# A decoder layer on one core: scan items cut in halves, the feed-forward's front moved into the attention loop, and the q projection moved ahead of the output projection

## The chip, the cores and the metric

One core of one Trainium2 chip runs the whole program. The time is device microseconds of one execution, the median over the runs. The engines are TensorE (PE, matmuls and transposes), VectorE (DVE), ScalarE (ACT), GpSimd (POOL) and the SyncE queue (SP), which issues most of the DMAs. Each runs its own list of instructions strictly in order and waits on semaphores.

## The reference

For x of 4 sequences of 256 tokens by 256 channels, all in float32:

```
x = x + attention(layernorm(x))      # 32 heads of 64, 8 K/V heads, rotary, causal
x = x + ssm(ctx_1024, z=layernorm(x))
x = x + ffn(layernorm(x))            # 704 hidden, int32 weights: (w - 128) * scale
```

The state space part computes a projection of the context, a causal convolution of 4 taps, u = silu(...), delta = softplus(...), and then for each of 16 states n the recurrence

```
state = state * exp(delta * A[:, n]) + (delta * u) * B[n]
y    += state * C[n]
y     = (y + D * u) * silu(z)
```

over 256 steps of each of the 4 sequences and 256 channels. The scan does not depend on x, only the last line does.

## The kernel before

**Units.** The attention is cut into 32 units (UNITS): unit u is sequence u // 8 and K/V head u % 8, with its 4 query heads. The loop runs from -2 to 31, and every engine has its own function `unit(u)` that writes down, by hand, what it does in that turn. The work of one unit is spread over several turns:

- TensorE, in this order: first transposes of the probabilities of unit u (`transpose_p`, L1160), the scores of unit u + 2 (`scores`, L1135, with the causal mask as a matmul, L1139), the two other groups of transposes, now and then another fill (below), the output projection of unit u - 2 (`out_project`, L1205), the spreading of the inverse row sums of unit u (`replicate`, L1171), the values of unit u (`values`, L1186 and L1190), and the q projection of unit u + 4 (`fill`, L1116).
- VectorE: the products of the rotary embedding of q of unit u + 3 (`rope`, L754), reciprocals (L773), the negative maxima of unit u + 2 (`negmax`, L765), the drive of a scan item (L835), the rotary products of K where there is one (L756), its scan (L843), the scaling of unit u's heads by the inverse row sums (`scale_attn`, L872), the item's product with C (L849), and after that any further item of the unit.
- ScalarE: the copies of the transposed probabilities (L543), exponentials of unit u + 2 for heads 0 and 1 (L536), copies of V or x where there are any (L516, L523), the copy of the spread row sums (`copy_rep`, L550), the widening of the next ones (L557), the exponentials for heads 2 and 3, and the decays of the scan items (L569), the first item's between the first two copies.
- GpSimd: the sums of the rotary embedding (L432) and, for the items of the turn before, a DMA that adds the item into y in SBUF (`add_y`, L443 and L450).
- SP: the K rows are moved into their slots (`move_k`, L302, four DMAs for each of four units), the rows of B and C are broadcast (`load_bc`, L309, and `load_bc_b`, L316), two for each state once the item that used the buffer is done.

**Fills and banks.** What TensorE projects is called a fill. K for a group of four units is filled in units 0, 4, ..., 24, V in units 2, 6, ..., 26, and the normalised x of the next sequence is transposed in units 3, 11 and 19 (`mid_fill`, L54). All of these and q share PSUM bank 0 of `ps_p`: `fill` waits (L1083 to L1088) until VectorE or ScalarE has read what was there before. The output projection adds up in bank 1. The scores have one buffer, `ps_s`: `scores(u)` waits for all exponentials of the unit before it (L1129).

**Scan items.** State n of channel half e is item v = 2n + e. The first 20 are whole, 1024 tokens, one in each of units 3 to 22. Items 20 to 31 are cut in halves of 512 tokens: first halves, two per unit, in units 23 to 28, second halves, 3, 3 and 2, in units 29 to 31, and four more in the feed-forward of the first sequence. `state` and `decay` have one buffer per e; halves use its two halves by turns (`region`, L105).

**The end.** After unit 31 come, per sequence, gating by silu(z), four transposes, the second sum and its statistics, the normalised x2, gate and up matmuls (L1309), the hidden product (L1021) and the down matmuls (L1324), with the result written by L1027 on VectorE.

## Time and profile before

| | us |
|---|---|
| median of 3 runs | 461.94 (459.89 to 463.06) |
| the profiled execution | 460.07 |
| its span, first to last instruction | 458.0 |
| TensorE matmuls busy | 401.3 (88%) |
| VectorE busy | 350.8 (77%) |
| ScalarE busy | 273.5 (60%) |
| GpSimd busy | 114.8 (25%) |
| mean granted TensorE clock | 0.946 of 2.4 GHz |

The span is shorter than the execution by what lies around the first and the last instruction. Busy shares are means over the start, the loop (from about 40 to 380 us) and the feed-forward (from about 380 us on). In the timeline a unit of the loop can be told by its scores, one row of L1135 with x32 in it.

### The profile page before, as it was taken

The numbers are of one execution on the slowest core, as the hardware profiler recorded it, in microseconds if no ns is written. First come the engines' busy times: TensorE is split into PE (matmuls) and PEld (weight loads), VectorE is DVE, ScalarE is ACT, GpSimd is POOL, SyncE is SP. The second block draws the span as 40 slices with busy tenths as digits, with TensorE's granted clock in tenths as the row PEclk, the third lists the DMA queues.
The fourth block names the chain that finished last, engine by engine and source line by source line (L and its number), as shares of the span: only waits on it lengthen the run. The fifth ranks groups of instructions, "written<-read, shape, count | busy, mean of one in ns | idle before, by whom it ended". The sixth has DMA issues, their size and how long they took to land.

```text
span 458.0 us, 8690 instructions
## 1 busy us (share of the span) xinstructions
PE 401.3 (88%) x3188; PEld 319.2 (70%) x3188; DVE 350.8 (77%) x448; ACT 273.5 (60%) x789; POOL 114.8 (25%) x122
## 2 busy tenths in 40 slices
PE   5969989799999999999999999884995765778996
PEld 3754677688888888888888888763884543556774
DVE  3785667998899999899998987828687878685431
ACT  3274996577767787776777877652666860314220
POOL 3421211151143214115322411422015223220000
PEclk9989999999999999999999999995897979597999
DMA  8858530157946865763674476373344485220000
GB/s 174 162 101 236 147 86 1 61 123 140 315 104 134 223 148 100 174 160 64 159 209 78 104 165 148 72 154 97 64 77 83 77 190 108 52 46 24 24 23 23
DMA packets 51385, 53.00 MB, mean 116 GB/s; under 512 B 29992, under 2 KB 35312, under 8 KB 51344
## 3 DMA queue, kind: packets, MB, share of 16 engines
q1 hardware_dynamic: 42976, 34.74, 29.5%
q0 software_dynamic: 6336, 16.78, 20.2%
q10 hardware_dynamic: 2032, 0.94, 0.8%
q8 instruction: 25, 0.41, 0.4%
q14 instruction: 16, 0.13, 0.1%
HBM read 26.36 MB, written 1.18 MB: 60 GB/s over the span
## 4 chain that ended last, share of the span: by engine, by line
PE 52%; issue 17%; DVE 12%; ACT 8%; POOL 5%; DMA 3%; SPq 2%; DVEq 0%; ACTq 0%; POOLq 0%
PE ps_p L1116 10%; PE ps_p L1205 7%; PE ps_s L1135 6%; PE ps_s L1309 5%; PE ps_r L1160 4%; PE ps_p L1324 4%; PE ps_r L1186 4%; ACT prob L536 3%; PE ps_p L1109 2%; PE ps_s L1139 2%; SPq L302 2%; DVE state L843 2%; DVE nmax L765 2%; PE ps_r L1171 2%; PE ps_r L1190 2%
## 5 line engine op out<-in xcount | busy, mean ns | idle before, releaser
L536 ACT ACTIVATE prob<-ps_s,nmax 128x256 f32<-128x256 f32 (+1 forms) x256 | 104.7, 431 | 31.8 <-DVE nmax L765 31.7
L432 POOL TENSOR_TENSOR rq<-tmp 128x512 f32<-128x512 f32 x32 | 41.5, 1298 | 197.8 <-DVE tmp L754 197.6
L543 ACT ACTIVATE scr<-ps_r 128x512 f32<-128x512 f32 x96 | 54.1, 596 | 50.6 <-PE ps_r L1160 50.3
L1160 PE MATMUL ps_r<-ident,prob 128*128 128x128 f32 x384 | 55.7, 281 | 18.4 <-ACT scr L543 8.4
L765 DVE TENSOR_REDUCE nmax<-ps_s 128x4 f32<-128x1024 f32 x64 | 57.9, 946 | 16.3 <-PE ps_s L1139 16.3
L1116 PE MATMUL ps_p<-xt_all,wq 128*128 128x256 f32 x256 | 64.3, 394 | 0.0
L1205 PE MATMUL ps_p<-wo,attn_t 128*128 128x256 f32 x256 | 63.6, 393 | 0.0
L1160 PEld LDWEIGHTS ps_r<-ident,prob 128*128 128x128 f32 x384 | 46.2, 145 | 24.6 <-ACT scr L543 9.4
L843 DVE TENSOR_TENSOR_SCAN state<-decay,state 128x1024 f32<-128x1024 f32 (+1 forms) x32 | 60.5, 1890 | 2.6 <-ACT decay L569 1.7
L1135 PE MATMUL ps_s<-kt,rq 32*128 32x128 f32 (+1 forms) x1024 | 53.2, 343 | 6.1 <-ACT prob L536 4.6
L536 ACT ACTIVATION_READ_ACCUMULATOR prob<-ps_s,nmax 128x1 f32 x256 | 55.4, 217 | 0.0
L1135 PEld LDWEIGHTS ps_s<-kt,rq 32*128 32x128 f32 x1024 | 45.5, 191 | 13.8 <-issue 10.9
L1116 PEld LDWEIGHTS ps_p<-xt_all,wq 128*128 128x128 f32 x256 | 46.9, 192 | 10.8 <-issue 5.2
L1205 PEld LDWEIGHTS ps_p<-wo,attn_t 128*128 128x128 f32 x256 | 49.3, 199 | 6.6 <-issue 0.2
L835 DVE TENSOR_TENSOR state<-du,bc 128x512 f32<-128x512 f32 (+1 forms) x44 | 40.7, 924 | 11.7 <-DMA bc<-bc_scratch 10.4
L849 DVE TENSOR_TENSOR state<-state,bc 128x512 f32<-128x512 f32 (+1 forms) x44 | 42.8, 974 | 0.5
L754 DVE TENSOR_TENSOR tmp<-ps_p,tab 128x1024 f32<-128x1024 f32 x32 | 38.9, 1215 | 2.9 <-PE ps_p L1116 2.7
L1186 PE MATMUL ps_r<-scr,vv 128*64 128x256 f32 x256 | 40.1, 392 | 0.0
L872 DVE TENSOR_TENSOR attn_t<-ps_r,scr 128x512 f32<-128x512 f32 x32 | 21.8, 680 | 23.0 <-PE ps_r L1190 19.3
L569 ACT ACTIVATE decay<-delta,a_neg 128x1020 f32<-128x1020 f32 (+1 forms) x32 | 31.6, 988 | 12.6 <-DVE state L843 6.4
L682 ACT ACTIVATE kt<-ps_s,sgu 128x256 f32<-128x256 f32 (+1 forms) x24 | 11.4, 473 | 32.2 <-PE ps_s L1309 31.7
L550 ACT ACTIVATE scr<-ps_r 128x512 f32<-128x512 f32 x32 | 19.4, 606 | 16.5 <-PE ps_r L1171 16.5
...
## 6 DMA issues: line engine op xcount, KB each, us to landing
...
bc<-bc_scratch SPq DMA_DIRECT2D x24, 256.0 KB, 4.4
y<-state POOLq DMA_DIRECT2D x24, 256.0 KB, 3.9
...
xs<-x SPq DMA_DIRECT2D x4, 256.0 KB, 3.4
```

Of the source, the lines that this page charges most:

```text
L432: nc.gpsimd.tensor_tensor(o, tmp[:, r % 2, 0, :].rearrange("p (c s) -> p c s", c=2), tmp[:, r % 2, 1, :].rearrange("p (c s) -> p c s", c=2 ...
L536: nc.scalar.activation(prob[:, r, h, lo:hi], ps_s[:, h, lo:hi], ACT.Exp, bias=nmax[:, r, t, h:h + 1], accum_out=rsum[:, r, t, h:h + 1]).th ...
L543: nc.scalar.activation(pt[:, f, :], ps_r[:, f % 2, :], ACT.Copy).then_inc(pt_copied, 1)
L765: nc.vector.tensor_reduce(nmax[:, r, t, :], ps_s[:, :, a:z], AX.X, ALU.max, negate=True).then_inc(nmax_done, 1)
L835: nc.vector.tensor_tensor(state[:, e, region(i)], du[:, e, lo:hi], bc[:, n % 2, 0, lo:hi], ALU.mult).then_inc(drive_done, 1)
L843: nc.vector.tensor_tensor_scan(s_i, decay_of(i), s_i, 0.0, ALU.mult, ALU.add).then_inc(decay_free, 1)
L849: nc.vector.tensor_tensor(s_i, s_i, bc[:, (v // 2) % 2, 1, lo:hi], ALU.mult).then_inc(hc_done, 1)
L1116: last = nc.tensor.matmul(o, lhs, xt, start=(k == 0), stop=(k == KT - 1))
L1135: nc.tensor.matmul(ps_s[:, h, lo:lo + keys], rq[a:z, r, c, t * P:(t + 1) * P], kt[a:z, u % RING, c, 0:keys], start=(t == 1 and c == 0), st ...
L1160: last = nc.tensor.transpose(ps_r[:, f % 2, k * P:(k + 1) * P], src, ident[:])
L1186: last = nc.tensor.matmul(o[:, pair * S:(pair + 1) * S], v, pt[:, pair, odd * S:(odd + 1) * S], start=True, stop=False)
L1205: last = nc.tensor.matmul(ps_p[:, 1, t * HID:(t + 1) * HID], attn_t[:, u % 4, k, t * P:(t + 1) * P], wo[:, 2 * g + k, :], start=(g == 0 an ...
```

## The change

Six edits, one per part:

1. **Items.** `scan_items` writes a new list. Units 3 to 22 get items 0 to 22: in units 6, 8, 12, 14, 18 and 20 three half items' worth of work, elsewhere two, so that six items are cut between two units. First halves of items 23 to 31 are in units 23 to 26 (2, 3, 2, 2), second halves in units 27 to 31 (2, 2, 2, 2, 1). No item is left for the feed-forward. `earlier` works out for each item which adds to y must have landed before its part of the state is written again.
2. **SP.** In each turn the broadcasts of B and C are issued ahead of the K moves, and the four moves of a group are split between two turns, two and two.
3. **ScalarE for VectorE.** The layer norm of sequences 1 to 3 and the dequantisation of gate and up weights are ScalarE activations at the end of its turns; GpSimd works out the factor they need.
4. **Statistics.** Those of the first sequence are taken in unit 26 and those of the two next in unit 29 instead of all three in unit 27; the first silu(z) moves from unit 30 to 29.
5. **The front of the feed-forward.** Gating of sequence 0 is in unit 30, its normalised x2 and the first gate and up tiles in unit 31, its down projection right behind.
6. **q.** From unit 0 on, TensorE projects q of unit u + 4 right after the other fill, ahead of output projection, spreading and values.

TensorE in unit 8, before (L1116 with wk is K's fill, with wq q's; L1205 the output projection, L1171 the spreading, L1186 and L1190 the values):

```order
L1116 MATMUL ps_p<-xt_all,wk 128x256 [waits xt_sb,rope_mul]
L1116 MATMUL ps_p<-xt_all,wk 128x256 x3
L1205 MATMUL ps_p<-wo,attn_t 128x256 [waits attn_copied]
L1205 MATMUL ps_p<-wo,attn_t 128x256 x3
L1171 MATMUL ps_r<-ident,scr 128x128 [waits pt_copied,wide_done]
L1171 MATMUL ps_r<-ident,scr 128x128 x3
L1186 MATMUL ps_r<-scr,vv 64x256 [waits pt_copied,v_copied]
L1186 MATMUL ps_r<-scr,vv 64x256
L1190 MATMUL ps_r<-scr,vv 64x128 x2
L1186 MATMUL ps_r<-scr,vv 64x256 x2
L1190 MATMUL ps_r<-scr,vv 64x128 x2
L1116 MATMUL ps_p<-xt_all,wq 128x256 [waits xt_sb,rope_mul]
```

and with the change (the same steps are L1185, L1274, L1240, L1255 and L1259):

```order
L1185 MATMUL ps_p<-xt_all,wk 128x256 [waits xt_sb,rope_mul]
L1185 MATMUL ps_p<-xt_all,wk 128x256 x3
L1185 MATMUL ps_p<-xt_all,wq 128x256 [waits xt_sb,rope_mul]
L1185 MATMUL ps_p<-xt_all,wq 128x256 x3
L1274 MATMUL ps_p<-wo,attn_t 128x256 [waits attn_copied]
L1274 MATMUL ps_p<-wo,attn_t 128x256 x3
L1240 MATMUL ps_r<-ident,scr 128x128 [waits pt_copied,wide_done]
L1240 MATMUL ps_r<-ident,scr 128x128 x3
L1255 MATMUL ps_r<-scr,vv 64x256 [waits pt_copied,v_copied]
L1255 MATMUL ps_r<-scr,vv 64x256
L1259 MATMUL ps_r<-scr,vv 64x128 x2
L1255 MATMUL ps_r<-scr,vv 64x256 x2
```

q's matmuls, with their wait for the rotary products that read bank 0, now follow K's directly, and the spreading, whose copy ScalarE waits for, comes behind them.

VectorE in unit 8, from the drive to the rotary products of the next unit, before:

```order
L835 TENSOR_TENSOR state<-du,bc 128x1024 [waits y_in1,ssm_ready,bc_in0]
L756 SCALAR_TENSOR_TENSOR tmp<-ps_p,tab 128x1024 [waits rope_add,proj_done]
L843 SCALAR_TENSOR_TENSOR state<-decay,state 128x1024 [waits decay_done,drive_done]
L872 TENSOR_TENSOR attn_t<-ps_r,scr 128x512 [waits wo_done,rep_copied,pv_done]
L849 TENSOR_TENSOR state<-state,bc 128x1024 [waits decay_free]
L754 TENSOR_TENSOR tmp<-ps_p,tab 128x1024 [waits rope_add,proj_done]
```

and with the change:

```order
L914 TENSOR_TENSOR state<-du,bc 128x512 [waits y_in10,ssm_ready,bc_in0]
L838 SCALAR_TENSOR_TENSOR tmp<-ps_p,tab 128x1024 [waits rope_add,proj_done]
L922 SCALAR_TENSOR_TENSOR state<-decay,state 128x512 [waits decay_done,drive_done]
L951 TENSOR_TENSOR attn_t<-ps_r,scr 128x512 [waits wo_done,rep_copied,pv_done]
L928 TENSOR_TENSOR state<-state,bc 128x512 [waits decay_free]
L914 TENSOR_TENSOR state<-du,bc 128x1024 [waits y_in01,y_in00,y_in02,ssm_ready,bc_in1]
L922 SCALAR_TENSOR_TENSOR state<-decay,state 128x1024 [waits decay_done,drive_done]
L928 TENSOR_TENSOR state<-state,bc 128x1024 [waits decay_free]
L836 TENSOR_TENSOR tmp<-ps_p,tab 128x1024 [waits rope_add,proj_done]
```

Half an item stands where a whole one stood, and a whole one, with waits for three counts of adds to y, has come behind the scaling of the heads (L951).

TensorE from the values of unit 30 on, with the change (L1365 transposes the gated y, L1377 the normalised x2, L1229 the probabilities of unit 31):

```order
L1259 MATMUL ps_r<-scr,vv 64x128 x2
L1255 MATMUL ps_r<-scr,vv 64x256 x2
L1259 MATMUL ps_r<-scr,vv 64x128 x2
L1365 MATMUL ps_s<-ident,kt 128x128 [waits gz_done]
L1365 MATMUL ps_s<-ident,kt 128x128 x3
L1229 MATMUL ps_r<-ident,prob 128x128 [waits rep_copied,exp_done]
L1229 MATMUL ps_r<-ident,prob 128x128 x3
L1229 MATMUL ps_r<-ident,prob 128x128 [waits attn_copied]
L1229 MATMUL ps_r<-ident,prob 128x128 x3
L1229 MATMUL ps_r<-ident,prob 128x128 [waits pt_copied]
L1229 MATMUL ps_r<-ident,prob 128x128 x3
L1377 MATMUL ps_s<-ident,kt 128x128 [waits xh2_done]
```

Before, none of L1365 and L1377's work stood inside the loop: unit 31's transposes followed unit 30's values, and the gated transposes came behind unit 31.

The diff, cut to what the list above names:

```
+SPLIT = 23
+SPLIT_N = (SPLIT + 1) // 2
+LONG_UNITS = (6, 8, 12, 14, 18, 20)
+FIRST_HALVES = {23: 2, 24: 3, 25: 2, 26: 2}
+LAST_HALVES = {27: 2, 28: 2, 29: 2, 30: 2, 31: 1}
+DECAYS_B = {UNITS - 4: 3, UNITS - 3: 4}
+
+
+def scan_items():
+
...
+    for u in range(UNITS):
+        at = len(order)
+        n = 0 if u < 3 or u >= 23 else 3 if u in LONG_UNITS else 2
+        while n:
+            if half == 0 and n >= 2:
+                order.append((v, 0, L))
+                v, n = v + 1, n - 2
+            else:
+                order.append((v, half * L // 2, (half + 1) * L // 2))
+                v, half, n = v + half, 1 - half, n - 1
+        per.append(len(order) - at)
+    for part, table in ((0, FIRST_HALVES), (1, LAST_HALVES)):
+        v = SPLIT
+        for u, n in table.items():
+            for _ in range(n):
+                order.append((v, part * L // 2, (part + 1) * L // 2))
+                v += 1
+            per[u] = n
+    return order, per
...
+def earlier(i, span):
+
+
+    e, (lo, hi) = ITEMS[i][0] % 2, span(i)
+    mine = [j for j in range(i) if ITEMS[j][0] % 2 == e]
+    counts = []
+    for k in range(3):
+        met = [n for n, j in enumerate([j for j in mine if kind(j) == k]) if span(j_of(mine, k, n))[0] < hi
+               and span(j_of(mine, k, n))[1] > lo]
+        counts.append(met[-1] + 1 if met else 0)
+    return counts
+
...
             for u in range(UNITS):
-                if u % KG == 0 and u // KG + 1 < GROUPS:
-                    for i in range(KG):
-                        move_k(u // KG + 1, i)
+                for i in items(u - 1):
+                    next_bc(i)
                 if u in (1, 2):
                     load_x(u + 1)
-                for i in items(u - 1):
-                    next_bc(i)
+                if u % KG < 2 and u // KG + 1 < GROUPS:
+                    for i in (0, 1):
+                        move_k(u // KG + 1, u % KG * 2 + i)
                 if u == 3:
                     sp.wait_ge(ssm_ready, 1 + 2 * EB)
...
-                                        ).then_inc(y_b[e], 16)
+                for k, n in enumerate(earlier(i, tokens)):
+                    if n:
+                        pool.wait_ge(y_in[e][k], 16 * n)
+                nc.gpsimd.dma_start(y[:, e, lo:hi], state[:, e, region(i)], accum_op=ALU.add
+                                    ).then_inc(y_in[e][kind(i)], 16)
...
@@ -655,9 +722,25 @@
                     for e in range(EB):
                         act.wait_ge(sp_w, e + 1)
                         nc.scalar.activation(y[:, e, :], state[:, e, :], ACT.Ln).then_inc(sp_l, 1)
-                if u == UNITS - 2:
+                if u in (0, KVH + 2, 2 * KVH + 2):
+                    normalise_x(u // KVH + 1)
+                if u == 11:
+                    act.wait_ge(ffn_in, 16 * 8)
+                    nc.scalar.activation(wgu[:, 0, :, :], wgu_i[:], ACT.Copy, bias=-ZERO_POINT).then_inc(wq_done, 1)
+                if u == 14:
+                    act.wait_ge(up_in, 16)
+                    nc.scalar.activation(wgu[:, 1, :, :], wgu_i[:], ACT.Copy, bias=-ZERO_POINT).then_inc(wq_done, 1)
+                if u == UNITS - 3:
                     act.wait_ge(r1_done, 2)
                     silu_z(0)
+
+            def normalise_x(b):
+
+                act.wait_ge(x_in[b], 16)
+                act.wait_ge(ln_mean, 2 * b)
+                for i in range(b * TB, (b + 1) * TB):
...
                 n = v // 2
-                if i < FIRST_B:
+                if n >= SPLIT_N and kind(i) == 2:
+                    dve.wait_ge(bc_b[n % 2], ((n - SPLIT_N) // 2 + 1) * 32)
+                else:
                     dve.wait_ge(bc_in[n % 2], (n // 2 + 1) * 32)
-                else:
-                    dve.wait_ge(bc_b[n % 2], ((n - WHOLE // 2) // 2 + 1) * 32)
                 dve.wait_ge(ssm_ready, 1 + 2 * (e + 1))
-                if 2 <= i < WHOLE + 4:
-                    dve.wait_ge(y_in[e], 16 * (min(i, WHOLE) // 2))
-                elif WHOLE + 4 <= i < FIRST_B + 4:
-                    dve.wait_ge(y_in[e], 16 * (i // 2 - 1))
-                elif i >= FIRST_B + 4:
-                    dve.wait_ge(y_b[e], 16 * ((i - FIRST_B) // 2 - 1))
+                for k, m in enumerate(earlier(i, place)):
+                    if m:
+                        dve.wait_ge(y_in[e][k], 16 * m)
                 nc.vector.tensor_tensor(state[:, e, region(i)], du[:, e, lo:hi], bc[:, n % 2, 0, lo:hi], ALU.mult
...
@@ -933,14 +1007,20 @@
                     rope(("k", u // KG + 1))
                 for i in todo[:1]:
                     scan(i)
+                if u == UNITS - 1:
+                    split_x2(0)
                 if u >= 0:
                     scale_attn(u)
                 for i in todo[:1]:
                     times_c(i)
-                if u == UNITS - 1:
-                    gate_z(0)
                 for i in todo[1:]:
                     item(i)
+                if u == UNITS - 2:
+                    x1_nmr(1, LAST, 3)
+                    gate_z(0)
+                    sum_x2(0)
...
@@ -1250,6 +1319,10 @@
                 f = mid_fill(u)
                 if f:
                     fill(f)
+                if u == UNITS - 1:
+                    transpose_x2(0)
+                if u >= 0 and u + 4 < UNITS:
+                    fill(("q", u + 4))
                 if u >= LAG:
                     out_project(u - LAG)
                 if u >= 0:
@@ -1257,9 +1330,17 @@
                     values(u)
                 if u == 0:
                     dt_project(1, 1)
+                if u == UNITS - 2:
+                    transpose_gz(0)
                 if u == UNITS - 1:
                     out_project(u - 1)
-                if u + 4 < UNITS:
+                    gate_up(0, range(0, 2))
+                    transpose_gz(1)
+                    out_project(u)
+                    gate_up(0, range(2, HT))
+                    transpose_x2(1)
+                    down(0)
+                if u < 0:
                     fill(("q", u + 4))
```

## Rows read from the trace of the kernel before

**Rows 1.** Windows: length, busy us and instructions of PE, PEld, DVE, ACT, POOL; clock, DMA.

```profile
84.10:97.70 13.60, 10.92 (x96) 9.02 (x96) 13.53 (x15) 7.05 (x22) 5.48 (x3) 1.00 0.43 117
...
162.00:201.00 39.00, 39.00 (x354) 32.56 (x352) 35.47 (x35) 28.88 (x88) 11.51 (x9) 1.00 0.65 152
...
314.40:321.30 6.90, 4.55 (x13) 3.43 (x13) 6.80 (x10) 2.52 (x9) 2.97 (x3) 0.50 0.51 97
```

**Rows 2.** Timeline of unit 5: start us, us, engine, line, operation, tiles, count.

```profile
97.64 1.59 PE L1135 MATMUL ps_s<-kt,rq 32*128 32x256 f32 x32
...
102.22 0.60 PE L1171 MATMUL ps_r<-ident,scr 128*128 128x128 f32 x4
...
103.27 0.61 ACT L550 ACTIVATE scr<-ps_r 128x512 f32<-128x512 f32 x1
...
104.20 1.99 PE L1116 MATMUL ps_p<-xt_all,wq 128*128 128x256 f32 x8
...
105.76 0.25 ACT L536 ACTIVATION_READ_ACCUMULATOR prob<-ps_s,nmax 128x1 f32 x1
...
106.56 1.59 PE L1135 MATMUL ps_s<-kt,rq 32*128 32x256 f32 x32
```

**Rows 3.** Timeline of unit 6, with a V projection.

```profile
112.18 0.61 ACT L516 ACTIVATE vv<-ps_p 128x512 f32<-128x512 f32 x1
...
112.86 0.60 PE L1171 MATMUL ps_r<-ident,scr 128*128 128x128 f32 x4
...
114.95 0.69 DVE L872 TENSOR_TENSOR attn_t<-ps_r,scr 128x512 f32<-128x512 f32 x1 [0.95 <-PE ps_r L1190]
...
117.20 1.59 PE L1135 MATMUL ps_s<-kt,rq 32*128 32x256 f32 x32
```

**Rows 4.** Timeline of unit 8, with K, and of unit 19, with x.

```profile
126.11 1.59 PE L1135 MATMUL ps_s<-kt,rq 32*128 32x256 f32 x32
...
131.15 1.22 DVE L756 SCALAR_TENSOR_TENSOR tmp<-ps_p,tab 128x1024 f32<-128x1024 f32 x1
...
235.57 1.59 PE L1135 MATMUL ps_s<-kt,rq 32*128 32x256 f32 x32
...
241.19 0.61 ACT L523 ACTIVATE xt_all<-ps_p 128x512 f32<-128x512 f32 x1
...
244.92 1.59 PE L1135 MATMUL ps_s<-kt,rq 32*128 32x256 f32 x32
```

**Rows 5.** Timeline at the start of unit 29's scores.

```profile
349.64 0.25 ACT L536 ACTIVATION_READ_ACCUMULATOR prob<-ps_s,nmax 128x1 f32 x1
...
350.04 2.30 PE L1135 MATMUL ps_s<-kt,rq 32*128 32x256 f32 x20 [1.04 <-ACT prob L536]
```

**Rows 6.** Timeline of unit 26, VectorE.

```profile
310.69 0.69 DVE L835 TENSOR_TENSOR state<-du,bc 128x512 f32<-128x512 f32 x1 [9.93 <-DMA bc<-bc_scratch]
```

**Rows 7.** Timeline, VectorE: scaling to next rotation; a second half item to the next.

```profile
105.01 0.67 DVE L872 TENSOR_TENSOR attn_t<-ps_r,scr 128x512 f32<-128x512 f32 x1
...
106.73 1.22 DVE L754 TENSOR_TENSOR tmp<-ps_p,tab 128x1024 f32<-128x1024 f32 x1
...
313.74 0.68 DVE L835 TENSOR_TENSOR state<-du,bc 128x512 f32<-128x512 f32 x1
...
316.32 1.22 DVE L754 TENSOR_TENSOR tmp<-ps_p,tab 128x1024 f32<-128x1024 f32 x1
```

**Rows 8.** Groups by line and shape: the scan of a whole item.

```profile
L843 DVE TENSOR_TENSOR_SCAN state<-decay,state 128x1024 f32<-128x1024 f32 x20 | 45.8, 2289 | 0.5
```

**Rows 9.** The page's DMA issues: the adds of half items to y.

```profile
y<-state POOLq DMA_DIRECT2D x24, 256.0 KB, 3.9
```

**Rows 10.** Timeline, VectorE: results of feed-forward blocks 0, 1 and 2.

```profile
411.42 0.69 DVE L1027 TENSOR_TENSOR x<-ps_p,xs 128x512 f32<-128x512 f32 x1
...
428.58 0.69 DVE L1027 TENSOR_TENSOR x<-ps_p,xs 128x512 f32<-128x512 f32 x1 [5.20 <-PE ps_p L1324]
...
442.20 0.69 DVE L1027 TENSOR_TENSOR x<-ps_p,xs 128x512 f32<-128x512 f32 x1 [5.20 <-PE ps_p L1324]
```

More of the change, by code:

```diff
@@ L44 @@
 NPAR = DC + 3 + NS
-WHOLE = 20
-ITEMS = [(v, 0, L) for v in range(WHOLE)]
-ITEMS += [(v, 0, L // 2) for v in range(WHOLE, 2 * NS)]
-ITEMS += [(v, L // 2, L) for v in range(WHOLE, 2 * NS)]
-FIRST_B = 2 * NS
-PER_UNIT = [0] * 3 + [1] * WHOLE + [2] * 6 + [3, 3, 2]
-IN_LOOP = sum(PER_UNIT)
-DECAYS_B = {UNITS - 4: 3, UNITS - 3: 4, UNITS - 2: 5}
+SPLIT = 23
[5 more added lines that the diff above has]
+def scan_items():
+    order, per = [], []
+    v, half = 0, 0
+    for u in range(UNITS):
[17 more added lines that the diff above has]
+    return order, per
+ITEMS, PER_UNIT = scan_items()
+FIRST_B = ITEMS.index((SPLIT, L // 2, L))
 def mid_fill(u):
@@ L560, in decays @@
             def decays(i):
-                (v, lo, hi), e = ITEMS[i], i % 2
-                if i < 2:
+                (v, lo, hi), e = ITEMS[i], ITEMS[i][0] % 2
+                if i < FIRST_B + 2:
                     act.wait_ge(zero_done, e + 1)
-                elif i < FIRST_B:
-                    act.wait_ge(decay_free, i - 1)
-                elif i == FIRST_B:
-                    act.wait_ge(decay_b, 2)
+                    met = [j for j in range(i) if ITEMS[j][0] % 2 == e and place(j)[0] < place(i)[1]
+                           and place(j)[1] > place(i)[0]]
+                    if met:
+                        act.wait_ge(decay_free, met[-1] + 1)
+                elif i == FIRST_B + 2:
+                    act.wait_ge(decay_b, 1)
                 nc.scalar.activation(
@@ L617, in unit @@
                     copy_pt(u, 0)
-                todo = [i for i in items(u) if i < FIRST_B]
+                at = FIRST_B + 2 + sum(n for w, n in DECAYS_B.items() if w < u)
+                todo = [i for i in items(u) if i < FIRST_B + 2] + list(range(at, at + DECAYS_B.get(u, 0)))
                 for i in todo[:1]:
@@ L637, in unit @@
                 for i in todo[1:]:
-                    decays(i)
-                at = FIRST_B + sum(n for w, n in DECAYS_B.items() if w < u)
-                for i in range(at, at + DECAYS_B.get(u, 0)):
                     decays(i)
@@ L672, in copy_x2t, with gates @@
                 act.wait_ge(x2t_ps, b + 1)
[L673 removed]
+                nc.scalar.activation(xh2_t[:, 0, :, :], x2t_bank(b).rearrange("p (k s) -> p k s", k=KT),
                                      ACT.Copy).then_inc(x2t_sb, 1)
[L676 to L677 removed]
+            def gates(b, tiles):
+                for i in tiles:
                     act.wait_ge(gu_ps, b * HT + i + 1)
@@ L983, in gate_z @@
                 nc.vector.tensor_tensor(gz, y[:, :, b * S:(b + 1) * S], sz, ALU.mult).then_inc(gz_done, 1)
-            for u in range(-2, UNITS):
-                unit(u)
             def sum_x2(b):
@@ L1030, in ffn @@
             def ffn(b, last):
-                if not last:
+                if not last and b:
                     gate_z(b + 1)
                 for i in range(HT):
-                    hidden(b, i)
-                    if i == 0 and not last:
+                    if b or i > 1:
+                        hidden(b, i)
+                    if i == (1 if b == 0 else 0) and not last:
                         sum_x2(b + 1)
@@ L1041, in ffn @@
                 if b == 0:
-                    item(IN_LOOP + 2)
-                    item(IN_LOOP + 3)
                     x1_stats(LAST, B)
-                    x1_nmr(LAST, B, 3)
+                    x1_nmr(LAST, B, 5)
                 result(b)
-            sum_x2(0)
-            item(IN_LOOP)
-            norm_x2(0)
+            for u in range(-2, UNITS):
+                unit(u)
+            for i in range(2):
+                hidden(0, i)
             add_attention(LAST)
-            split_x2(0)
-            item(IN_LOOP + 1)
             ffn(0, False)
```

180 lines of the change are left out of this document (89 added, 91 removed).

## The prediction

> **What bounds the kernel now.** I read the windows first, then the timeline of single units, then the stalls. From 162 to 201 us TensorE is busy 39.00 of 39.00 us and VectorE 35.47 [rows 1]: the middle of the kernel runs at TensorE's pace, with VectorE close behind. I measure a unit from the start of its scores, S, to the next S. Unit 5 takes 8.92 us (97.64 to 106.56) [rows 2]; unit 6, with a V projection, 10.64 (106.56 to 117.20) [rows 2, 3], and one with K as long; unit 19, which transposes x, 9.35 (235.57 to 244.92) [rows 4].
>
> The chain through ScalarE is nearly as long. In unit 5 TensorE spreads the row sums (L1171) at 102.22, ScalarE copies them (L550) at 103.27, and the last exponential ends at 105.76 + 0.25 = 106.01, 2.74 after that copy began. The next scores, which wait for all eight exponentials, start at 106.56 [rows 2]: 0.55 us of room. The copy itself could have begun 0.63 after the spreading, at 102.85, but ScalarE was at earlier exponentials until 103.27: 0.42 more. So the room is 0.97. Where scores did wait for exponentials, they came 0.15 after the last one: 349.64 + 0.25 = 349.89, then 350.04 [rows 5].
>
> **The q projection moves ahead of the spreading.** It takes 1.83 us (from 104.20 to the four transposes, 0.53 ahead of 106.56) [rows 2]. Spreading stood at S+4.58 (102.22) [rows 2]; now at S+6.41. Then 0.63 to the copy, 2.74 to the last exponential, 0.15 to the next scores: a closed ring of 9.93 us against 8.92, **+1.0** in a plain unit (1.83 less the 0.97 of room, plus the wait's 0.15).
>
> K, V, x and q use one PSUM bank, so q must also wait until the tile before it is read. Before, output projection, spreading and values covered that; now nothing does. A second fill takes 1.72 (spreading at 112.86, S+6.30, against S+4.58) [rows 2, 3].
> - K: VectorE starts its rotation at 131.15, S+5.04, for 1.22 [rows 4]. q starts at S+6.32 with the wait's 0.06 instead of S+4.57; add 1.83, 1.72 and 3.52: next S at 13.40, **+2.76**.
> - V: its copy runs at 112.18, S+5.62, for 0.61 [rows 3]; q at S+6.35, unit 13.43: **+2.79**.
> - x: its copy also at S+5.62 (241.19) [rows 4]; unit 13.43: **+4.08**.
>
> Units 5 to 28 took 350.04 - 97.64 = 252.4 us [rows 2, 5]. Their new rings are 5 K x 13.40, 6 V x 13.43, 2 x x 13.43, 10 plain x 9.93 and unit 28, without q, 8.9: 282.7. Stalls of before are no part of that, the largest being 9.93 us in unit 26, where VectorE waits for the B row [rows 6] that SP had queued behind sixteen K moves; rows now go first.
>
> **Scan items come behind the ring, not beside it.** Scaling (L872) starts 2.09 after spreading (112.86, 114.95) [rows 3], and in order behind it come the product with C and any second item. In unit 5 scaling at 105.01 leads to the next rotation at 106.73, 1.72 later [rows 7]. With spreading at its new place VectorE is free r = 2.09 + 1.72 - 3.52 = 0.3 us after the next S. A half item more takes 2.58 (313.74 to 316.32) [rows 7]; a full one 4.7 (scan 2.29 [rows 8], drive and product like the rotation's 1.22 each [rows 7]). So r is 2.9 after full plus half, 2.4 after two halves, 4.5 after half plus full, 4.9 after three halves. q waits for the rotation, r + 1.29: in a plain unit this costs r - 1.55, 1.3 in unit 7 and 2.9 in unit 9. Unit 9 has more: its full scan reuses a state half that unit 8's first item, a half, left. That item's add to y is issued by GpSimd only behind unit 9's rotation and its add, at S+7.1, and takes 3.9 to land [rows 9]; the drive, due at 7.5, starts near 11, and with the statistics r is 4.3 in unit 10. There V's fill starts late, and negative maxima, exponentials and V's copy follow: 4.0 lost. By the same steps: units 7 and 13 1.3 each; 8, 20, 24 1.0; 9, 15, 21 2.9; 10 4.0; 14 1.5; 16 3.4; 18 1.9; 19 2.0; 22 2.5; 25 3.4; 26 2.1; 27 1.8. Sum 37 (ends: 0, if all is hidden, and 55, if the first scan of each long pair also waits). Units 5 to 28: 282.7 + 37 - 252.4 = **+67**.
>
> Units 0 to 4 hold two K, one V, one x and one plain: 2 x 2.76 + 2.79 + 4.08 + 1.0 = 13.4. The softplus steps follow the scaling in units 1 to 3, and the scaling comes 1.8 later: twice that, 3.6. **+17**.
>
> Layer norm and two dequantisations go to ScalarE, idle 10 of 39 us [rows 1], at its units' ends. Each lasts up to 1.7 (1408 elements by a copy's 0.61 for 512 [rows 2]); the start of the next unit's transposes covers it, and I take 0 (4 us in all without that cover).
>
> **The tail.** From unit 29's scores to the end of feed-forward block 0 it took 411.42 - 350.04 = 61.4; block 1 17.16, block 2 13.62 [rows 5, 10]. After: units 29 to 31 carry 7.1, 5.1 and 5.1 of TensorE's work (unit 5 less q, then less scores), two more output projections 3.4, block 0 13.6: 34. One chain cannot overlap: last decays, first gate and its table load ahead of unit 30's copies, then scaling, second item, gate, sum, statistics, normalisation one after another. I estimate 19 us of waits on it and the low clock after them: 53 (ends: 40 and 61.4). Block 1 no longer waits for scans: 13.6. **-12.**
>
> **Sum:** 67 + 17 - 12 = +72 on the span of 458.0: 530. The profiled execution's own time is 2.1 above its span and the median of the runs 1.9 above that execution: **534 us** for the new median.
>
> A rule of the Trainium skill speaks against this change in its own way. "Perfetto Trace Analysis", section Matmuls, wants independent groups to rotate through banks so that the emptying of one overlaps the matmuls of the next. By it alone only the 17 units with two fills lose, 1.76 each (3.06 with x), some 34 us; the rows add the ring.
>
> **Rivals.** *The rings alone.* VectorE's lateness is hidden by room I do not see. For it: in 162 to 201 us VectorE is idle 3.5 us [rows 1] and units are now longer. Against: its order puts second items behind the scaling. 534 - 37 - 2 = **495**.
>
> *Faster: TensorE's own work is the bound, and the ring has room.* Place: the gap between the last exponential and the next scores. Price of the move: 1.83. It decides if the room reaches 1.83 rather than 0.97, and if K's and V's tiles are read well before S+6.3. Units then keep 8.92 and 10.64, which makes 231.9 of the 252.4; the tail's 12 goes too, and VectorE's overrun gives back 8 (in units 12 to 19 its work grows to 82 us in 78). 462 - 20.5 - 12 + 8 = **437**. For it: 39.00 of 39.00. The same document of the Trainium skill, section Identifying the Most-Contended Engine, says to optimise the engine with most occupancy first. By it a reorder that leaves TensorE's work alone while scans are evened out costs nothing: this rival. The rows give a closed ring, so it gets 0.07.
>
> *The clock falls as well.* Busy 10.92 of 13.6 us left the granted clock at 1.00; after the stall at 307 it was 0.50 for 6.9 us [rows 1]. The new units are busy some 72%, idle in pieces of 1 to 4 us. If every other one of 27 units loses half of such a stretch, 13 x 3.4 = 44, less what the waits hide: **560 to 578**. "TensorE: Matmul & The Clock Gate", section HAM oscillation, in the Trainium skill describes a loop whose wait comes back each time and throttles TensorE each time.
>
> **Chances.** Forecast 0.62; rings alone 0.13; clock 0.13; faster 0.07; no change 0.03; slower in another way 0.02. Faster by over 1% 0.07, within 1% 0.03, slower by over 1% 0.90; about 1% is what a measurement can tell. The forecast's own range is 510 to 552, by the ends of lateness and tail. The whole range takes in the rings alone and leaves out most of the clock case: **490 to 558**.
>
> **What would show it.** Plain units of 9.9 us, in each of them the copy L550 waiting for TensorE and the scores for exponentials; q's matmuls idle for 1.8 to 3 us in K, V and x units; TensorE busy near 72% in the middle; VectorE waiting for y in units 9, 15 and 21; no 10 us wait for the B row. Plain units near 9 us, or q starting at S+4.6 in K units, would prove the prediction wrong; a granted clock below 0.9 in the middle would prove it too low.

## The result and the profile after

| | before | after |
|---|---|---|
| median, us | 461.0 (459.9 to 463.1, 4 runs) | 551.0 (545.2 to 554.4, 4 runs) |
| ratio | | 1.185, 95% interval 1.175 to 1.195 |
| profiled span | 458.0 | 552.6 |
| TensorE busy | 401 us | 425.7 us (77%) |
| VectorE busy | 351 us | 347.1 us (63%) |

Some executions of a kernel run over 1.5% above its fastest at a lower granted clock, and the profiled one of after (554.4 us, clock 0.925) is among them, 6 to 9 us above the two of after that are not, so differences below are taken between executions that are not: 546.7 us for after (545.2 and 548.2), 526.2 for e2 (one execution), 536.0 for e5 (two), 480.7 for e6 and 451.9 for e9. By these the changed kernel is 86 us slower than the 461, by the medians 90; I had said 534, in a range of 490 to 558, and 551 is at the upper end of the 510 to 552 that I had worked out for the forecast itself.

Stretches of the kernel after: start and end, length, then busy time (instructions) of TensorE, its weight loads, VectorE, ScalarE and GpSimd, the granted clock, DMA share, GB/s. The rows are units 5, 6, 7, 8, 9, 10, 22, 23, 25 and 28, each from its scores to the next; those of before are in [rows 1].

```profile
119.86:129.66 9.80, 8.93 (x84) 7.48 (x85) 8.30 (x9) 7.05 (x23) 2.09 (x2) 1.00 0.89 270
129.66:143.01 13.35, 10.93 (x92) 8.92 (x93) 8.31 (x9) 7.54 (x24) 2.08 (x2) 1.00 0.48 123
143.01:154.27 11.26, 9.20 (x85) 7.52 (x85) 9.05 (x13) 7.25 (x24) 2.95 (x3) 1.00 0.70 165
154.27:168.66 14.39, 11.20 (x93) 8.95 (x93) 9.74 (x13) 7.24 (x24) 5.06 (x4) 1.00 0.34 65
168.66:181.52 12.86, 9.20 (x85) 7.51 (x85) 7.46 (x7) 8.09 (x24) 2.96 (x3) 1.00 0.85 182
181.52:200.76 19.24, 13.38 (x92) 10.00 (x93) 14.47 (x17) 7.64 (x24) 3.38 (x6) 0.82 0.35 92
...
358.46:375.95 17.49, 13.10 (x92) 10.04 (x93) 11.28 (x11) 7.53 (x24) 2.07 (x2) 0.90 0.34 91
375.95:385.76 9.81, 8.94 (x84) 7.48 (x85) 6.72 (x10) 6.63 (x23) 2.07 (x2) 1.00 0.29 55
400.06:416.16 16.10, 11.94 (x85) 9.50 (x85) 11.08 (x15) 7.85 (x25) 3.83 (x4) 0.79 0.72 155
444.94:458.51 13.57, 9.55 (x76) 7.13 (x76) 8.08 (x11) 7.61 (x25) 3.15 (x4) 0.79 0.41 78
```

A plain unit that nothing makes late takes 9.80 (forecast 9.93), the first unit with V 13.35 (13.43). Units 7, 8 and 9 take 11.26, 14.39 and 12.86; forecast were 11.23, 14.40 and 12.83. Wherever the clock stood at 1.00 the sum of ring and lateness holds within 0.15 us. Where it fell, the unit is longer than forecast.

Timeline of unit 5 of after, TensorE and then ScalarE, against [rows 2]:

```profile
119.86 1.59 PE L1204 MATMUL ps_s<-kt,rq 32*128 32x256 f32 x32 [0.87 <-ACT prob L597]
...
122.70 1.89 PE L1185 MATMUL ps_p<-xt_all,wq 128*128 128x256 f32 x8
124.43 1.89 PE L1274 MATMUL ps_p<-wo,attn_t 128*128 128x256 f32 x8
126.15 0.60 PE L1240 MATMUL ps_r<-ident,scr 128*128 128x128 f32 x4
```

```profile
126.79 0.60 ACT L611 ACTIVATE scr<-ps_r 128x512 f32<-128x512 f32 x1 [1.19 <-PE ps_r L1240]
127.28 0.62 ACT L618 ACTIVATE scr<-rinv 128x512 f32<-128x512 f32 x1
127.80 0.47 ACT L597 ACTIVATE prob<-ps_s,nmax 128x256 f32<-128x256 f32 x1
...
129.30 0.22 ACT L597 ACTIVATION_READ_ACCUMULATOR prob<-ps_s,nmax 128x1 f32 x1
```

This is the ring: spreading at S+6.29, ScalarE idle 1.19 us until it may copy, last exponential ending at 129.52, next scores at 129.66. Unit 12 shows K's share of the bank wait:

```profile
222.12 1.99 PE L1185 MATMUL ps_p<-xt_all,wq 128*128 128x256 f32 x8 [1.58 <-DVE tmp L838]
```

The waits of units 5 to 28 in after: engine and line, whose work it waited for, us in total, times, longest.

```profile
PE ps_s L1204 <- ACT prob L597: 20.9, 24, 0.9
PE ps_p L1185 <- DVE tmp L836: 18.9, 11, 3.3
PE ps_p L1185 <- ACT vv L577: 11.8, 6, 2.6
PE ps_p L1185 <- DVE tmp L838: 8.3, 5, 2.1
PE ps_p L1185 <- ACT xt_all L584: 6.2, 2, 3.4
```

```profile
DVE state L914 <- DMA y<-state: 13.1, 3, 5.5
```

The first row is the ring, in 24 of 24 units. The next four are q waiting for the bank or for a late rotation. TensorE was busy 260.6 of the 338.65 us of these units, 77% and not the 72% that I had named as a sign, and q waited 1.55 to 1.58 us in a K or V unit that nothing else made late, not 1.8. The last is VectorE waiting for adds to y, in units 9, 15 and 21.

### The profile page after: what moved, and what is told of

Same layout as the page of the kernel before. It is cut to its first block, busy times and chain, and to the rows that moved or that the text cites. A ratio compares the mean times of both kernels' runs of the same rounds, so it can differ in the third digit from the quotient of the medians.

```text
span 552.6 us, 8813 instructions
## 1 busy us (share of the span) xinstructions
PE 425.7 (77%) x3188; PEld 331.6 (60%) x3188; DVE 347.1 (63%) x450; ACT 278.2 (50%) x800; POOL 117.5 (21%) x132
## 4 chain that ended last, share of the span: by engine, by line
issue 42%; PE 26%; DVE 12%; POOL 8%; ACT 7%; DMA 4%; POOLq 0%; DVEq 0%; ACTq 0%
PE ps_p L1185 6%; PE ps_p L1407 4%; POOL y L514 4%; PE ps_p L1274 4%; DMA y<-state 3%; ACT prob L597 3%; PE ps_s L1392 3%; POOL rk L503 2%; PE ps_r L1255 1%; POOL rq L503 1%; DVE tmp L836 1%; DVE nmax L847 1%; PE ps_s L1204 1%; DVE state L928 1%; PE ps_r L1240 1%
## 5 line engine op out<-in xcount | busy, mean ns | idle before, releaser
L1185 PE MATMUL ps_p<-xt_all,wq 128*128 128x256 f32 x256 | 78.3, 459 | 50.3 <-DVE tmp L836 15.6
L951 DVE TENSOR_TENSOR attn_t<-ps_r,scr 128x512 f32<-128x512 f32 x32 | 22.1, 689 | 131.2 <-PE ps_r L1259 131.2
L1185 PEld LDWEIGHTS ps_p<-xt_all,wq 128*128 128x128 f32 x256 | 54.8, 224 | 67.5 <-DVE tmp L836 17.5
L1274 PE MATMUL ps_p<-wo,attn_t 128*128 128x256 f32 x256 | 68.2, 414 | 0.0
L922 DVE TENSOR_TENSOR_SCAN state<-decay,state 128x512 f32<-128x512 f32 (+1 forms) x40 | 67.1, 1677 | 1.5
L1229 PE MATMUL ps_r<-ident,prob 128*128 128x128 f32 x384 | 57.9, 288 | 12.0 <-ACT scr L604 9.2
L1274 PEld LDWEIGHTS ps_p<-wo,attn_t 128*128 128x128 f32 x256 | 55.3, 218 | 9.8 <-issue 0.2
L1229 PEld LDWEIGHTS ps_r<-ident,prob 128*128 128x128 f32 x384 | 44.5, 146 | 21.1 <-ACT scr L604 10.5
L597 ACT ACTIVATION_READ_ACCUMULATOR prob<-ps_s,nmax 128x1 f32 x256 | 53.6, 209 | 0.0
L914 DVE TENSOR_TENSOR state<-du,bc 128x512 f32<-128x512 f32 (+1 forms) x47 | 41.2, 876 | 13.1 <-DMA y<-state 13.1
L514 POOL DMA_DIRECT2D y<-state x47 | 41.4, 972 | 23.5 <-DVE state L928 20.4
L1255 PE MATMUL ps_r<-scr,vv 128*64 128x256 f32 x256 | 41.1, 400 | 0.0
L632 ACT ACTIVATE decay<-delta,a_neg 128x510 f32<-128x510 f32 (+1 forms) x40 | 36.7, 921 | 7.8 <-DVE decay L899 7.8
```

Source lines behind the costliest of these rows:

```text
L514: nc.gpsimd.dma_start(y[:, e, lo:hi], state[:, e, region(i)], accum_op=ALU.add).then_inc(y_in[e][kind(i)], 16)
L597: nc.scalar.activation(prob[:, r, h, lo:hi], ps_s[:, h, lo:hi], ACT.Exp, bias=nmax[:, r, t, h:h + 1], accum_out=rsum[:, r, t, h:h + 1]).th ...
L922: nc.vector.tensor_tensor_scan(s_i, decay_of(i), s_i, 0.0, ALU.mult, ALU.add).then_inc(decay_free, 1)
L1185: last = nc.tensor.matmul(o, lhs, xt, start=(k == 0), stop=(k == KT - 1))
L1229: last = nc.tensor.transpose(ps_r[:, f % 2, k * P:(k + 1) * P], src, ident[:])
L1255: last = nc.tensor.matmul(o[:, pair * S:(pair + 1) * S], v, pt[:, pair, odd * S:(odd + 1) * S], start=True, stop=False)
```

## The experiments

Theory: q's place ahead of the spreading closes the ring and uncovers the bank wait, and the scans come late behind it. Rivals: the new scan placement is what costs, whatever q does; or the clock.

**e1: q back at the unit's end, the rest as changed.**

```
-                if u >= 0 and u + 4 < UNITS:
-                    fill(("q", u + 4))
...
-                if u < 0:
+                if u + 4 < UNITS:
                     fill(("q", u + 4))
```

> The changed kernel with the q projection back at the end of its unit; scan items, row order and feed-forward front stay as changed. Theory (the place of q makes the loss): the ring opens again, plain units return to 8.9 us, K and V units to 10.6; units 5 to 28 then take 231.9 us of TensorE's pace, 8 of VectorE's overrun and the 4.7 by which unit 28 was longer than rings and lateness say, 245 in all; 95 before unit 5 and the 94 of the changed kernel's tail: 436 us (430 to 446), the time of the rival 'TensorE's own work is the bound'. Rival (the long scan units cost by themselves, whatever the place of q): units 9, 10, 15, 16, 21, 22 stay 2 us or more above their TensorE work and the time is 455 us or more.

Measured: 477.5 us (474.0 to 479.0), ratio to before 1.030 (1.023 to 1.036). So q's move costs 69 us in the changed kernel. But the rest of the change, for which I had computed 436, is slower than before by itself: the rival here came out. VectorE's wait for y in its units 5 to 28:

```profile
DVE state L914 <- DMA y<-state: 19.5, 9, 6.6
```

**e2: the kernel before, with q moved and nothing else.**

> The kernel before with one edit: q ahead of the output projection. Its scan items are one full one a unit up to unit 22. Theory (ring and bank wait come with the place of q alone): plain units 9.9, K and V units 13.4, x units 13.4, and where items are single no lateness; 30 us more in units 5 to 28, 17 before them, 5 of lateness and 3 of clock behind the two-half units: 517 us if the longer units hide the stalls of before (the B row in unit 26), 538 if these stay, 530 taken. Rival (most of the 90 us come from the new scan placement meeting the ring): plain units near 9, K and V units at most 11.5, 480 us or less.

Measured: 535.1 us (526.2 to 535.6); the 526.2 is 64 above the 462.6 beside it, and both are inside what was expected. Units 6, 7 and 8 of it, with one full item each (unit 9 takes 9.81):

```profile
125.14:138.49 13.35, 10.93 (x93) 8.92 (x93) 8.31 (x9) 7.54 (x24) 2.08 (x2) 1.00 0.79 231
138.49:148.29 9.80, 8.93 (x85) 7.48 (x85) 8.31 (x9) 7.04 (x23) 2.09 (x2) 1.00 0.63 162
148.29:161.66 13.37, 10.93 (x92) 8.92 (x93) 9.35 (x10) 7.04 (x23) 5.24 (x3) 1.00 0.30 61
```

V 13.35, K 13.37, plain 9.80: the ring and the bank wait come with q's place alone, and a single item makes none of these units late. Units that carry statistics besides are late here too (unit 10 takes 14.21, unit 18 15.22), and the wait for the B row stays: unit 26 takes 20.49. Units 7, 8 and 9 of after are 1.5, 1.0 and 3.1 longer than these; that is what the placement adds beside the ring.

**e3: q behind the output projection, still ahead of the spreading.**

```
+                if u >= LAG:
+                    out_project(u - LAG)
                 if u >= 0 and u + 4 < UNITS:
                     fill(("q", u + 4))
-                if u >= LAG:
-                    out_project(u - LAG)
                 if u >= 0:
                     replicate(u)
```

> The changed kernel with q behind the output projection, still ahead of the spreading of the row sums. The ring keeps its 1.83 us of q, the bank wait is covered by 1.89 us of output projection. Theory (two separate terms): plain units stay 9.9, K and V units fall from 13.4 to 11.65, x units to 10.4, the lateness of VectorE loses most of its bite, since q starts 1.9 later, and with the short idle pieces the lower clock goes: 551 less 19 (K, V), 6 (x), 22 (lateness), 14 (clock) and 10 (units 0 to 4): 480 us (470 to 495). Rival (any place ahead of the spreading costs the same, the bank wait being hidden): 540 us or more. Second rival (the bank wait is all, the ring has room): plain units 8.9 and under 465 us.

Measured: 512.4 us (506.7 to 513.9), ratio to before 1.105 (1.098 to 1.113). Units 12 and 9 of it:

```profile
195.44:207.09 11.65, 10.78 (x92) 8.93 (x93) 9.36 (x10) 8.28 (x24) 5.26 (x3) 1.00 0.77 208
153.63:165.68 12.05, 9.25 (x85) 7.41 (x85) 7.49 (x8) 7.97 (x24) 2.95 (x3) 1.00 0.77 190
```

Both terms are told apart: the K unit that nothing makes late is 11.65 to the hundredth, the ring's 9.8 stays in plain units. The x unit 11 takes 11.62, not 10.4. The total missed by 32 since lateness did not go: unit 9 is 12.05, not near 9.9. Nor did the lower clock: units 10, 16 and 22 take 18.14, 18.24 and 15.67 at 0.81, 0.81 and 0.78. A late rotation delays not only q but the negative maxima and the first exponentials behind it, and the copy stands behind these on ScalarE. In unit 9 of e3 ScalarE waits 3.88 us for the maxima:

```profile
161.21 0.47 ACT L597 ACTIVATE prob<-ps_s,nmax 128x256 f32<-128x256 f32 x1 [3.88 <-DVE nmax L847]
```

The last exponential then ends near 165.5, and the next scores start at 165.68; q's own wait for the rotation was 1.06. "Perfetto Trace Analysis", section Matmuls, in the Trainium skill would have groups rotate through banks; with one bank, 1.89 us of other work between the two fills did that service here.

**e4: the kernel before, rows ahead of K moves on SP, K moves two at a time.**

> The kernel before with the order of the transfer queue alone changed: rows ahead of K moves, these two at a time. Theory: the 9.93 us wait of VectorE for the B row in unit 26 goes and nothing takes its place: 453 us (450 to 456). Rival: the wait was covered by later work or comes back at the K moves, whose keys then arrive late: 460 us or more.

Measured: 452.1 us (451.2 to 454.0), ratio 0.978 (0.973 to 0.983). The 9.93 us wait of [rows 6] is gone (unit 26 takes 11.6 instead of 23.2) and nothing takes its place. This part of the change is worth 10 us.

**e5: the changed kernel with GpSimd's order changed.**

```
             for u in range(-2, UNITS):
+                for i in items(u - 1):
+                    add_y(i)
+                if u == UNITS - 4:
...
                 if u + 3 < UNITS:
                     add_rope(("q", u + 3))
-                for i in items(u - 1):
-                    add_y(i)
```

> The changed kernel with GpSimd's order alone changed: the adds to y of the unit before stand ahead of the rotation's add, and so does the zeroing of the decay tiles in wq. Theory (three terms of the excess over rings and lateness are waits behind GpSimd's rotation add): the add of unit 9's first half was issued at 175.7 though its product ended at 173.3; 2.4 us earlier, VectorE's waits for y in units 9, 15 and 21 fall from 5.5, 4.0 and 3.6 to about 3.1, 1.6 and 1.2, and with them the lower clock behind them in part; ScalarE's 5.96 us wait for the zeroing in unit 28 goes: 551 less 7, 3 and 5: 536 us (529 to 542). Rival (the landing of the adds is late because of other transfers, and the late decays in unit 28 are covered): 546 us or more.

Measured: 540.1 us (534.2 to 542.6), ratio 1.158 (1.150 to 1.167): 11 us less than after (536.0 against 546.7), inside the expectation. VectorE's waits for y fell from 13.1 to 0.3 us, so more than the 2.4 each went; unit 10 takes 14.21 instead of 19.24, unit 22 13.34 instead of 17.49, both with the clock back at 1.00. Unit 28 takes 9.95 instead of 13.57. There ScalarE had stood at the first decay of the unit, ahead of the copies that the spreading needs:

```profile
451.05 0.77 POOL L553 MEMSET wq<- 128x16 f32 x1
451.85 0.72 ACT L632 ACTIVATE wq<-delta,a_neg 128x510 f32<-128x510 f32 x1 [5.96 <-POOL wq L553]
...
453.69 1.09 PE L1240 MATMUL ps_r<-ident,scr 128*128 128x128 f32 x4 [4.01 <-ACT scr L604]
```

(rows of after). GpSimd zeroed those tiles only behind the rotation's add and two adds to y.

**e6: the kernel before with q between spreading and values.**

> The kernel before with q between the spreading of the row sums and the products with V. Theory (it is the place ahead of the spreading that closes the short ring): K and V units stay 10.64 us; plain units 9.3, since scaling now starts 1.8 later and the loop through VectorE (rotation, maxima, exponentials) takes 18.5 us over two units; 466 us (462 to 472). Rival (any earlier place of q costs the ring's 1.83 in each unit): 490 us or more.

Measured: 481.3 us (479.5 to 488.7), ratio 1.039 (1.032 to 1.046). Neither: plain units are 8.87, not 9.3, and K and V units 10.6, so behind the spreading the short ring is open. But units 0 to 4 took 9.2 us more, units 10 to 12, 18, 19, 24, 25 and 27 0.7 to 1.8 more each, where VectorE carries statistics or two items, or where q waits for x:

```profile
259.01 1.99 PE L1116 MATMUL ps_p<-xt_all,wq 128*128 128x256 f32 x8 [1.21 <-ACT xt_all L523]
```

My two-unit loop of 18.5 us was wrong: two plain units take 17.7. What the later scaling costs comes where VectorE has more than one item and a rotation to do.

**e7: the changed kernel, widening behind the last exponentials.**

```
-                if -1 <= u < UNITS - 1:
-                    widen(u + 1)
                 if u + 2 < UNITS:
                     exps(u + 2, (2, 3))
+                if -1 <= u < UNITS - 1:
+                    widen(u + 1)
```

> The changed kernel with one exchange on ScalarE: the widening of the reciprocals behind the last four exponentials rather than ahead of them. In the ring from spreading to the next scores the widening stands for 0.52 us (127.28 to 127.80 in unit 5). Theory (that ring sets the pace of every unit that is not late): plain units 9.3, K, V and x units 0.5 shorter too, 25 units: 538 us (532 to 545). Rival (the pace is set elsewhere, by GpSimd's add or by the scaling): no change, 551.

Measured: 547.5 us (544.4 to 548.4), ratio 1.182 (1.176 to 1.188). Units 5, 7 and 9:

```profile
119.64:128.93 9.29, 8.93 (x85) 7.48 (x85) 8.31 (x9) 7.05 (x23) 2.09 (x2) 1.00 0.90 267
141.76:153.02 11.26, 9.20 (x85) 7.52 (x85) 9.10 (x12) 7.24 (x24) 2.96 (x3) 1.00 0.69 162
167.45:181.77 14.32, 10.66 (x84) 8.57 (x85) 10.63 (x10) 7.97 (x24) 2.96 (x3) 0.88 0.77 180
```

The ring is confirmed (9.80 to 9.29, the 0.51 taken out), the total is not: 547.5 is no less than the 546.7 of after, which is the time that the rival gave. A late unit is paced by VectorE's rotation (unit 7 stays at 11.26), and in units 9, 14, 21 and 27 the clock fell where it had not; in units 10 and 22 it came back.

**e8: q at the end, with e5's order on GpSimd.**

> The changed kernel with q at the unit's end and with the adds to y and the zeroing ahead of GpSimd's rotation add. Theory (VectorE's 19.5 us of waits for y in nine places are half of what the new scan placement costs): three large waits 2.4 shorter each, some clock behind them, 3 in unit 28: 462 us (456 to 468). Rival (the loop exponentials, copy, scaling, two items, rotation, maxima, exponentials is what binds, and takes up what the waits release): 470 us or more.

Measured: 451.5 us (450.9 to 457.4), ratio to before 0.979 (0.971 to 0.986). GpSimd's order was worth 26 us to e1, more than the 15 expected, 3.0 of them in unit 28, where the zeroing stood; no wait for y is left in units 5 to 28. This kernel and e5 differ in q's place alone: 84 us (536.0 less 451.5). Units 9 and 10 of it (before: 8.91 and 10.64):

```profile
142.89:154.11 11.22, 9.18 (x86) 7.36 (x85) 11.12 (x11) 7.26 (x24) 2.34 (x3) 1.00 0.85 192
154.11:166.36 12.25, 12.25 (x92) 10.33 (x92) 11.35 (x15) 8.37 (x25) 3.67 (x7) 0.86 0.69 181
```

**e9: e8 with e7's exchange.**

> The kernel with q at the unit's end and GpSimd's new order, and besides the widening of the reciprocals behind the last four exponentials. Theory (scores waited for exponentials in seven places of units 5 to 28 there, 9.0 us in all): 0.5 us less in each of these, 3.5 in all: 448 us (445 to 451). Rival (the widening has to be early in late units, or the waits move elsewhere): 451.5 or more.

Measured: 452.9 us (448.9 to 460.8), ratio 0.978 (0.975 to 0.982). The total is outside the 445 to 451 expected and not told apart from e8's (451.9 against 451.5). In the traces units 7, 9, 13, 15, 21, 25 and 27 took 4.0 us less together, close to the 3.5 expected, and units 8, 14 and 20 1.2 more. Units 10, 16 and 22 took 3.7 less, with the clock at 1.00 instead of 0.86, and unit 26 took 3.7 more. Unit 0 took 18.5 us at a clock of 0.63 instead of 13.6 at 0.87. Both traces are of the longest execution of their kernel (457.4 and 460.8), so they do not say why the totals are alike.

**e10: e4 with the adds to y first.**

> The kernel before with rows ahead of K moves, and the adds to y of the unit before ahead of the rotation's add on GpSimd; scan placement, q and feed-forward front as before. Theory (that kernel's VectorE waits for y only once between units 5 and 28, for 1.4 us): 451 us (449 to 453), no difference that can be told from the 452 without it: the order on GpSimd matters only where a unit ends in a second item whose state comes free late.

Measured: 451.8 us (449.2 to 454.1), ratio 0.978 (0.975 to 0.981): no difference from e4. The adds' order costs only together with the new placement.

**e11: e8 with thin second items.**

It leaves out part of the computation. The product's lines; the drive is changed in the same way:

```
-                (v, lo, hi), s_i = ITEMS[i], state[:, ITEMS[i][0] % 2, region(i)]
+                (v, lo, hi), r = ITEMS[i], region(i)
+                w = THIN if thin(i) else hi - lo
+                s_i = state[:, v % 2, r.start:r.start + w]
                 dve.wait_ge(decay_free, i + 1)
-                nc.vector.tensor_tensor(s_i, s_i, bc[:, (v // 2) % 2, 1, lo:hi], ALU.mult).then_inc(hc_done, 1)
+                nc.vector.tensor_tensor(s_i, s_i, bc[:, (v // 2) % 2, 1, lo:lo + w], ALU.mult).then_inc(hc_done, 1)
```

> The kernel with q at the unit's end and GpSimd's new order; the drive and the product of every second item of units 6 to 22 cover 16 columns rather than the whole, which leaves their scans in and part of the computation out (VectorE works 1.2 us less in a unit with a second half, 2.2 less where the second item is full). Theory (the loop exponentials, copy of the row sums, scaling, product, second item, rotation, maxima sets the pace of units 7 to 9, 13 to 15 and 19 to 21, and the clock falls behind them): these units come back to within 0.4 of 8.9 and 10.6, the three drops of the clock go, 14 us in all: 438 us (434 to 443). Rival (they are long by ScalarE's decays and TensorE's own waits): 449 us or more.

Measured: 445.0 us (442.0 to 448.1), ratio 0.966 (0.961 to 0.972). Units 6 to 22 took 174.7 us instead of e8's 185.8 (e4: 168.6), and no clock drop is left in them; the 11.1 are less than the 14 expected (unit 8 still 12.14, unit 9 10.10), and the total is above the 434 to 443 expected and below the rival's 449. So in these units 11.1 of the 17.2 us that the placement still costs in e8 go with VectorE's extra work in the loop rotation, maxima, exponentials, copy, scaling, product, second item, and with the clock behind it; the other 6 stay open. e1 shows that loop:

```profile
127.28 0.47 ACT L597 ACTIVATE prob<-ps_s,nmax 128x256 f32<-128x256 f32 x1 [2.16 <-DVE nmax L847]
...
137.23 0.47 ACT L597 ACTIVATE prob<-ps_s,nmax 128x256 f32<-128x256 f32 x1 [1.79 <-DVE nmax L847]
```

```profile
129.57 0.69 DVE L951 TENSOR_TENSOR attn_t<-ps_r,scr 128x512 f32<-128x512 f32 x1 [0.47 <-ACT scr L611]
130.18 0.68 DVE L928 TENSOR_TENSOR state<-state,bc 128x512 f32<-128x512 f32 x1
131.49 0.69 DVE L914 TENSOR_TENSOR state<-du,bc 128x512 f32<-128x512 f32 x1 [0.63 <-DMA y<-state]
...
134.18 1.22 DVE L836 TENSOR_TENSOR tmp<-ps_p,tab 128x1024 f32<-128x1024 f32 x1
...
135.43 1.77 DVE L847 TENSOR_REDUCE nmax<-ps_s 128x4 f32<-128x1024 f32 x2
```

One round is 137.23 - 127.28 = 9.95 us, 0.63 of it a wait for y, longer than TensorE's 8.98 of work in unit 7, and in it nothing waits for a q matmul.

## Why the prediction was right, and where it was not

Spans: 458.0 + 22.2 (before unit 5) + 86.3 (units 5 to 28) - 13.9 (tail) = 552.6. Forecast were 17, 67 and -12. Ring, bank wait and B row came as forecast and runs show them; the tail came in size. Wrong or mis-sized were where the placement's cost comes from, unit 28, the clock, and units 0 to 4.

- **Ring, +1.0 in a plain unit.** Right: 9.80 and 9.81, +0.9, in the units that are not late; shown by e2 and e7.
- **Bank wait.** Right: 13.35 and 13.38; TensorE waits in K units 8.3 in 5, in V units 11.8 in 6, in x units 6.2 in 2. e3 covers it and the 1.7 go. One slip: V's copy ends at S+6.23, so with the wait's 0.06 q was due at S+6.29, not 6.35; it came at 6.29 (135.95 less 129.66).
- **B row.** Right, and worth what the row said; e4.
- **Lateness of VectorE, 37.** Right unit by unit at clock 1.00 (units 7 to 9, 12 to 14, 20, 21, 24, 27 within 0.15), and right that units 9, 15 and 21 wait for y. Two things were wrong. I made q's wait for the rotation the only path; e3 shows another of nearly equal length through the exponentials. And I put all of it down to the ring: the rival "TensorE's work is the bound" at 437 priced the placement at 8 where e1 shows 38 between units 5 and 28 against e4 (279.1 and 241.1), and e8 still 18.7. That rival took VectorE's work in units 12 to 19 to grow to 82 us; in e8 it is 77.9. Its busy time gives no such cost; the loop shown with e11 does.
- **Unit 28, 8.9.** Missed: the first decay of that unit now stands ahead of ScalarE's copies and waits for GpSimd's zeroing; 4.7 above the forecast, of which e5 takes 3.6 away. The rest is open. The order of both engines held it; I had followed the decays only in the units before.
- **Clock.** Mis-sized. I gave it 0 between units 5 and 28 in the forecast and 26 to 44 in a rival, with 3.4 for each fall. It fell in nine units besides 28 (10, 11, 15, 16, 18, 19, 22, 25, 26), which are 15.2 us longer than ring and lateness, 0.4 to 2.8 each. Together with unit 28, that is the whole miss of 19 in that stretch. Two pairs of units with the same idle pieces on TensorE show the price of a fall. Unit 11 has 0.87 and 2.85 us in after, 0.86 and 2.84 in e5:

```profile
200.76:215.80 15.04, 11.32 (x88) 9.14 (x89) 8.32 (x9) 8.52 (x26) 2.10 (x2) 0.89 0.19 36
195.60:208.95 13.35, 9.64 (x88) 7.95 (x89) 8.32 (x9) 8.51 (x26) 2.14 (x2) 1.00 0.21 41
```

  (after, then e5). The 1.69 us are TensorE's own busy time, 11.32 against 9.64. Unit 18 takes 16.91 in after and 15.22 in e2, the same 1.69, again with the same pieces and the clock at 0.90 and 1.00. Unit 10 of after in pieces of 2 us:

```profile
184.00:186.00 2.00, 0.12 (x1) 0.13 (x2) 2.00 (x3) 0.00 (x0) 0.00 (x0) 1.00 0.00 0
186.00:188.00 2.00, 1.15 (x8) 0.75 (x8) 1.97 (x6) 1.19 (x2) 0.01 (x1) 0.66 0.08 12
188.00:190.00 2.00, 0.94 (x2) 0.84 (x3) 2.00 (x4) 0.00 (x0) 1.75 (x5) 0.50 0.92 336
190.00:192.00 2.00, 2.00 (x6) 1.56 (x5) 2.00 (x3) 0.56 (x3) 1.62 (x2) 0.50 0.46 176
192.00:194.00 2.00, 1.15 (x3) 0.42 (x3) 1.97 (x2) 1.64 (x8) 0.00 (x0) 0.63 1.03 197
```

  TensorE was idle for nearly all of two microseconds, then half idle, and ran at 1.2 GHz for some 6 us; half of what it did then is lost, less what waits hide. My sign for it, a clock below 0.9 in the middle, was too coarse: 0.93 over units 5 to 28 already held the 15 us. That the falls alone are the cause of the 15.2 is read from which units are longer and from these pairs, not from a run that held the clock; e5 does not separate it in units 10 and 22, since the waits for y went there too. Nor is the 15.2 a constant of the kernel: the trace is of its longest execution, and in e5's, units 15, 18, 19, 25 and 26 hold 8.4 us over the forecast. "TensorE: Matmul & The Clock Gate", section HAM oscillation, in the Trainium skill speaks of a wait that throttles in every round; here the ring's wait came in 24 of 24 units and the clock fell in 10.
- **Units 0 to 4, +17.** Too low: 24.7 more (81.4 us against 56.7), with clocks of 0.89, 0.90, 0.81 and 0.75 in units 0, 2, 3 and 4. In e2 they took 18.5 more. Units -2 and -1, of which I had said nothing, took 2.5 less, so that the stretch misses by 5 only; that is luck.
- **Layer norm and dequantisation on ScalarE, 0.** Right in the middle (units 11 and 12 of e1 are 9.35 and 10.64, as before); in unit 1 of e1 0.9 us more than before, which I don't tell apart from the decays.
- **Tail, -12.** Right: -13.9. Block 0's result comes 51.0 after unit 29's scores (forecast 53), 39.1 of them with TensorE busy at a clock of 0.89, block 1's 13.6 later:

```profile
509.48 0.69 DVE L1098 TENSOR_TENSOR x<-ps_p,xs 128x512 f32<-128x512 f32 x1 [2.63 <-PE ps_p L1407]
523.10 0.69 DVE L1098 TENSOR_TENSOR x<-ps_p,xs 128x512 f32<-128x512 f32 x1 [5.20 <-PE ps_p L1407]
```

In sum: q's place costs 64 to 84 us (e2 against before, e1 against after, e8 against e5), and rows first give 10. With front and placement changed, what follows unit 29's scores is 11 to 16 us shorter; no run has one without the other. In units 5 to 28 the placement takes that back, 19 in e8, and 26 more while GpSimd's adds to y and its zeroing stand behind the rotation. ScalarE's new work and the moved statistics have no run of their own. e4, e8, e9 and e10 are all some 2.2% faster than before and not told apart; the smallest edit, e4, is the one to take.
